# First layer's expert rows gathered and added inside the causal attention

### Which function is being tuned?

```python
def _L0_ffn_ref(x, Wr, Wg, Wu, Wd):          # 8 experts, 2 per token
    ...
    comb = jnp.zeros((N, E), x.dtype).at[tok, flat_idx].add(w_assign)
    g = jax.nn.silu(jnp.einsum('nh,eih->eni', xf, Wg))
    u = jnp.einsum('nh,eih->eni', xf, Wu)
    out_e = jnp.einsum('eni,ehi->enh', g * u, Wd)
    y = jnp.einsum('ne,enh->nh', comb, out_e)
    return y.reshape(Bb, Tt, Hh)

def _L1_xattn_ref(q, latent_kv, Wq, Wkv_expand, Wout):   # 16 heads of 32, 512 keys
    ...
    scores = jnp.einsum('bhqd,bhkd->bhqk', qh, kh) * inv_sqrt_d
    scores = jnp.where(causal, scores, jnp.finfo(scores.dtype).min)
    attn = jax.nn.softmax(scores, axis=-1)
    out = jnp.einsum('bhqk,bhkd->bhqd', attn, vh)
    out = out.transpose(0, 2, 1, 3).reshape(b, sq, H)
    return out @ Wout.T

x = x + _L0_xattn_ref(_layernorm(x, axis=-1), ctx_512, ...)
x = x + _L0_ffn_ref(_layernorm(x, axis=-1), ...)
x = x + _L1_xattn_ref(_layernorm(x, axis=-1), ctx_512, ...)
x = x + _L1_ffn_ref(_layernorm(x, axis=-1), ...)
```

### What was edited?

`combine` is gone. The attention gets the gathers and adds: the 8 of batch 0 in its prologue, ahead of all its other GpSimd and VectorE work (VectorE puts a split of the query weights behind every second add); the other 24 three at a time, issued by GpSimd at the heads of steps 0 to 7 and added by VectorE at the heads of steps 1 to 8. The row buffers lie where the split attention output will be, so the first write of that output waits for all adds; `variances` waits for the rows of its batch. The output weights' raw copy moves to the second half of the probability buffer, and their split moves from the prologue into steps 0 to 3. ScalarE splits the weights before it makes the deviations. Gates and slots are now allocated for the whole program.

```diff
-def combine(nc, t, g, m):
-    K = m.K
-    RING = 8
...
-        todo = [(tt, k) for tt in range(NT) for k in range(K)]
-
-        @block.gpsimd
-        def _(pool):
-            for n, (tt, k) in enumerate(todo):
-                if n >= RING:
-                    pool.wait_ge(added, n - RING + 1)
-                c = k * NT + tt
-                pool.indirect_dma_start(out=row[n % RING][:], out_offset=None, in_=m.y_dram,
-                                        in_offset=bass.IndirectOffsetOnAxis(ap=t.slot[:, c:c + 1], axis=0),
-                                        bounds_check=m.y_rows - 1, oob_is_err=False).then_inc(row_in[n % RING], 16)
-
-        @block.vector
-        def _(dve):
-            for n, (tt, k) in enumerate(todo):
-                c = k * NT + tt
-                dve.wait_ge(row_in[n % RING], 16 * (n // RING + 1))
-                if n:
-                    dve.wait_ge(added, n)
-                dve.scalar_tensor_tensor(out=t.x[:, tt, :], in0=row[n % RING][:], scalar=t.gate[:, c:c + 1], in1=t.x[:, tt, :],
-                                         op0=ALU.mult, op1=ALU.add).then_inc(added, 1)
-            dve.wait_ge(added, len(todo))
-
-
...
             dve.wait_ge(added, len(add_no))
 
 
-def causal_attention(nc, t, g):
+def causal_attention(nc, t, g, m):
     SC = float(np.float32(1.0) / np.sqrt(np.float32(HD)))
     GROUPS = B * NG
     UNITS = GROUPS * TB
...
     LAG = 2
     AT = [P * st * (st + 1) // 2 for st in range(TB + 1)]
     STEP = TB * P + HD
+    ROWS = 8
+    todo = [(tt, k) for tt in range(NT) for k in range(m.K)]
+    FIRST = TB * m.K
     with Scope(nc, "ca") as s:
+        row_in = [s.sem(f"row_in{r}") for r in range(ROWS)]
+        combined = s.sem("combined")
         wq_h, wq_l, wo_h, wo_l = (s.sb(n, [P, KD, D], F32R) for n in ("wq_h", "wq_l", "wo_h", "wo_l"))
         wk_h, wk_l, wv_h, wv_l = (s.sb(n, [P, D], F32R) for n in ("wk_h", "wk_l", "wv_h", "wv_l"))
         ctxT = s.sb("ctxT", [P, S])
...
         mask = s.sb("mask", [P, S])
         pt_h, pt_l = (s.sb(f"pt_{part}", [P, RING, S], F32R) for part in "hl")
         oT = s.sb("oT", [P, S])
-        oT_h, oT_l = (s.sb(f"oT_{part}", [P, NG, S], F32R) for part in "hl")
+        oT_parts = s.sb("oT_parts", [P, 2 * NG, S])
+        oT_h, oT_l = (oT_parts[:, i * NG:(i + 1) * NG, :].bitcast(F32R) for i in range(2))
+        row = [oT_parts[:, r, :] for r in range(ROWS)]
         raw = prob[:].rearrange("p a h w -> p (a h w)")
-        raw_q, raw_o = (raw[:, i * KD * D:(i + 1) * KD * D].rearrange("p (k d) -> p k d", d=D) for i in range(2))
-        raw_k, raw_v = (raw[:, (2 * KD + i) * D:(2 * KD + i + 1) * D] for i in range(2))
+        raw_q, raw_o = (raw[:, at:at + KD * D].rearrange("p (k d) -> p k d", d=D) for at in (0, GH * AT[TB]))
+        raw_k, raw_v = (raw[:, (KD + i) * D:(KD + i + 1) * D] for i in range(2))
         ps_s = [s.ps(f"ps_s{j}") for j in range(GH)]
         ps_t = [s.ps(f"ps_t{j}") for j in range(2)]
         ps_o = [s.ps(f"ps_o{j}") for j in range(2)]
...
         s_made, maxed, exped, recip, rows_made = (s.sem(n) for n in ("s_made", "maxed", "exped", "recip", "rows_made"))
         weighed, pad_put, o_split = (s.sem(n) for n in ("weighed", "pad_put", "o_split"))
         block = s.block()
+
+        def rows_at(v):
+            return range(FIRST + 3 * v, min(FIRST + 3 * v + 3, len(todo))) if v >= 0 else range(0)
 
         def begun(v, c):
             if c == 0 and v % TB == 0 and v < UNITS:
...
 
             def split_o(gr):
                 pool.wait_ge(emptied, use["r", gr] + 1)
+                if gr == 0:
+                    pool.wait_ge(combined, len(todo))
                 if gr >= NG:
                     pool.wait_ge(filled, use["y", gr // NG - 1, TB - 1] + 1)
                 pool.tensor_copy(oT_h[:, gr % NG, :], oT[:]).then_inc(o_split, 1)
                 pool.wait_ge(o_split, 2 * gr + 1)
                 pool.tensor_tensor(oT_l[:, gr % NG, :], oT[:], oT_h[:, gr % NG, :].bitcast(F32), ALU.subtract).then_inc(o_split, 1)
 
+            def gather_row(n):
+                tt, k = todo[n]
+                c = k * NT + tt
+                if n >= ROWS:
+                    pool.wait_ge(combined, n - ROWS + 1)
+                pool.indirect_dma_start(out=row[n % ROWS], out_offset=None, in_=m.y_dram,
+                                        in_offset=bass.IndirectOffsetOnAxis(ap=m.slot[:, c:c + 1], axis=0),
+                                        bounds_check=m.y_rows - 1, oob_is_err=False).then_inc(row_in[n % ROWS], 16)
+
+            for n in range(FIRST):
+                gather_row(n)
             split_ctx(0)
             pool.memset(pad_h[:].bitcast(F32), 0.0).then_inc(consts, 1)
             pool.memset(pad_l[:].bitcast(F32), 0.0).then_inc(consts, 1)
...
             pool.affine_select(out=mask[:, S - P:S], in_=mask[:, S - P:S], compare_op=ALU.is_ge, fill=-NEG, base=0,
                                pattern=[[-1, P]], channel_multiplier=1).then_inc(consts, 1)
             for v in range(LOOPS):
+                for n in rows_at(v):
+                    gather_row(n)
                 if v % TB == 0 and 0 <= v // TB - 1 < GROUPS:
                     make_rows(v // TB - 1)
                 if 0 <= v - 2 < HEADS:
...
                 gr, st, n = v // TB, v % TB, GH * v + j
                 w = (st + 1) * P
                 act.wait_ge(maxed, n + 1)
-                if gr >= 2:
+                if gr < 2:
+                    act.wait_ge(w_low, KD + 2 + gr * KD)
+                else:
                     act.wait_ge(filled, use["t", GH * (gr - 2) + j, TB - 1] + 1)
                     act.wait_ge(recip, gr - 1)
                 act.activation(prob[:, gr % 2, j, AT[st]:AT[st] + w], ps_s[j][:, 0:w], ACT.Exp, bias=nmin[:, n % 8:n % 8 + 1], scale=-1.0,
...
                 act.wait_ge(ln_var, b + 1)
                 act.activation(std[:], mv[:, :, 1], ACT.Sqrt, bias=t.ln_eps[:]).then_inc(ln_std, 1)
 
-            deviations(0)
             act.wait_ge(q_in, 16)
             for k in range(KD):
                 high_w(wq_h[:, k, :], raw_q[:, k, :])
-            for tt in range(TB):
-                high_hq(0, tt)
             act.wait_ge(kv_in, 32)
             high_w(wk_h[:], raw_k)
             high_w(wv_h[:], raw_v)
+            deviations(0)
+            for tt in range(TB):
+                high_hq(0, tt)
             high_q(0)
             high_k(0)
             act.wait_ge(o_in, 16)
-            for k in range(KD):
-                high_w(wo_h[:, k, :], raw_o[:, k, :])
-            act.wait_ge(w_low, 2 * KD + 2)
             for v in range(LOOPS):
+                if v < KD:
+                    high_w(wo_h[:, v, :], raw_o[:, v, :])
                 if v % 16 == 11 and v // 16 + 1 < B:
                     deviations(v // 16 + 1)
                 for c in range(TB):
...
                 dve.wait_ge(filled, use["y", b, tt] + 1)
                 dve.tensor_tensor(x_of(b, tt), bank("y", b, tt)[:], x_of(b, tt), ALU.add).then_inc(emptied, 1)
 
+            def add_row(n):
+                tt, k = todo[n]
+                c = k * NT + tt
+                dve.wait_ge(row_in[n % ROWS], 16 * (n // ROWS + 1))
+                if n:
+                    dve.wait_ge(combined, n)
+                dve.scalar_tensor_tensor(out=t.x[:, tt, :], in0=row[n % ROWS], scalar=m.gate[:, c:c + 1], in1=t.x[:, tt, :],
+                                         op0=ALU.mult, op1=ALU.add).then_inc(combined, 1)
+
             def variances(b):
+                dve.wait_ge(combined, FIRST * (b + 1))
                 for tt in range(TB):
                     dve.bn_stats(stats[:, tt, :], x_of(b, tt)).then_inc(ln_seq, 1)
                 dve.wait_ge(ln_seq, b * (TB + 1) + TB)
...
                     dve.wait_ge(filled, use[("h",) + before] + 1)
                 dve.tensor_scalar(hq[tt % 2][:], x_of(b, tt), mv[:, tt, 0:1], rstd[:, tt:tt + 1], ALU.subtract, ALU.mult).then_inc(hq_made, 1)
 
+            for n in range(FIRST):
+                add_row(n)
+                if n % m.K == m.K - 1:
+                    low_w(wq_l[:, n // m.K, :], raw_q[:, n // m.K, :], wq_h[:, n // m.K, :], n // m.K)
+            low_w(wk_l[:], raw_k, wk_h[:], KD)
+            low_w(wv_l[:], raw_v, wv_h[:], KD + 1)
             variances(0)
             inverse_deviations(0)
             put_hq(0, 0)
             put_hq(0, 1)
-            for k in range(KD):
-                low_w(wq_l[:, k, :], raw_q[:, k, :], wq_h[:, k, :], k)
             for tt in range(TB):
                 low_hq(0, tt)
                 if tt + 2 < TB:
                     put_hq(0, tt + 2)
-            low_w(wk_l[:], raw_k, wk_h[:], KD)
-            low_w(wv_l[:], raw_v, wv_h[:], KD + 1)
             low_q(0)
             low_k(0)
-            for k in range(KD):
-                low_w(wo_l[:, k, :], raw_o[:, k, :], wo_h[:, k, :], KD + 2 + k)
             dve.wait_ge(consts, 4)
             for v in range(LOOPS):
+                for n in rows_at(v - 1):
```

(11 more changed lines are left out.)

### What does the profiler show before the change?

One profiled execution on the slowest core, in us unless ns is written; L12 is line 12 of the kernel. 1 busy time (PEld: TensorE's weight loads), 2 busy tenths in 40 slices (PEclk: granted clock), 3 DMA queues, 4 the chain that ended last, 5 costly groups with the idle time before them and its releaser, 6 DMA issues. The chain is left out here.

```text
span 3081.5 us, 47970 instructions
## 1 busy us (share of the span) xinstructions
PE 2645.3 (86%) x16464; PEld 2227.2 (72%) x16464; DVE 2018.2 (65%) x3879; ACT 1593.1 (52%) x3448; POOL 1520.3 (49%) x1172
## 2 busy tenths in 40 slices
PE   6599999999999999966999178887875699999993
PEld 4388888878887888866999156666755588888882
DVE  2467766766677666635554456566655889989966
ACT  1366665656565666512342056555542277777740
POOL 0477767776777776603220411121110667777736
PEclk8799999999999999966999679999995799999997
DMA  9311111111111111014341500000002299999957
GB/s 375 116 42 45 56 46 62 63 46 45 56 56 45 45 54 37 28 69 143 135 139 65 163 5 4 1 4 1 1 37 84 99 316 345 346 334 344 340 187 215
DMA packets 107665, 354.06 MB, mean 115 GB/s; under 512 B 12464, under 2 KB 18224, under 8 KB 95536
## 3 DMA queue, kind: packets, MB, share of 16 engines
q1 hardware_dynamic: 75984, 221.62, 20.0%
q0 software_dynamic: 31456, 129.52, 12.5%
HBM read 286.61 MB, written 64.49 MB: 114 GB/s over the span
## 5 line engine op out<-in xcount | busy, mean ns | idle before, releaser
L377 POOL TENSOR_SCALAR la_prob<-la_prob,la_rsum 128x1024 f32<-128x1024 f32 x256 | 726.4, 2849 | 327.4 <-DVE la_rsum L637 327.1
L627 DVE TENSOR_TENSOR la_pt_l<-la_ps_t,la_pt_h 128x512 fp32r<-128x512 f32 x512 | 348.7, 686 | 129.4 <-ACT la_pt_h L541 125.3
L541 ACT CAST la_pt_h<-la_ps_t 128x512 fp32r<-128x512 f32 x512 | 296.3, 588 | 219.5 <-PE la_ps_t L460 219.5
L632 DVE TENSOR_REDUCE la_nmax<-la_ps_s 128x1 f32<-128x1024 f32 x256 | 306.6, 1219 | 99.2 <-PE la_ps_s L448 98.9
L548 ACT ACTIVATE la_prob<-la_ps_s,la_nmax 128x1024 f32<-128x1024 f32 x256 | 287.0, 1121 | 155.1 <-DVE la_nmax L632 146.8
L1629 DVE TENSOR_TENSOR ex_w_l<-moe_raw,ex_w_h 128x512 fp32r<-128x512 f32 x375 | 323.8, 918 | 50.7 <-ACT ex_w_h L1580 50.3
L460 PE MATMUL la_ps_t<-all_ident,la_prob 128*128 128x128 f32 x2048 | 313.4, 276 | 23.9 <-DVE la_pt_l L627 20.8
L476 PE MATMUL la_ps_o<-la_pt_h,la_kv_h 128*128 128x256 f32 x1024 | 329.5, 322 | 1.1 <-DVE la_pt_l L627 0.8
L460 PEld LDWEIGHTS la_ps_t<-all_ident,la_prob 128*128 128x128 f32 x2048 | 238.8, 141 | 88.5 <-issue 41.0
L477 PE MATMUL la_ps_o<-la_pt_l,la_kv_h 128*128 128x256 f32 x1024 | 288.6, 282 | 0.0
L478 PE MATMUL la_ps_o<-la_pt_h,la_kv_l 128*128 128x256 f32 x1024 | 288.1, 281 | 0.0
(11 more groups left out here) (333 smaller groups left out, 7172.7 us busy)
## 6 DMA issues: line engine op xcount, KB each, us to landing
y<-ex_y SPq DMA_DIRECT2D x146, 256.0 KB, 7.5
moe_raw<-in_wgu SPq DMA_DIRECT2D x33, 1024.0 KB, 6.0
la_mo<-out_weights SPq DMA_DIRECT2D x32, 1024.0 KB, 4.8
la_rec<-pair_weights SPq DMA_DIRECT2D x32, 640.0 KB, 3.9
moe_raw<-in_wd SPq DMA_DIRECT2D x33, 512.0 KB, 8.7
ex_wgu<-in_wgu SPq DMA_DIRECT2D x8, 1408.0 KB, 7.0
out_weights<-fold_mo SPq DMA_DIRECT2D x16, 512.0 KB, 4.5
xn<-rt_xn SPq DMA_DIRECT2D x32, 256.0 KB, 2.2
```

What stands on the lines that cost most here:

```text
L377: pool.tensor_scalar(prob[:, v % 2, a, d, :], prob[:, v % 2, a, d, :], rsum[:, n % 8:n % 8 + 1], None, ALU.mult).then_inc(normed, 1)
L541: act.copy(pt_h[:, n % RING, :], ps_t[m % 2][:]).then_inc(turn_high, 1)
L627: dve.tensor_tensor(pt_l[:, n % RING, :], ps_t[m % 2][:], pt_h[:, n % RING, :].bitcast(F32), ALU.subtract).then_inc(turn_low, 1)
L632: dve.tensor_reduce(nmax[:, n % 8:n % 8 + 1], ps_s[a][:], AX.X, ALU.max, negate=True).then_inc(maxed, 1)
```

### How long did it take before?

| | |
|---|---|
| median of 3 runs | 3087.33 us (3087.09 to 3088.63) |
| the profiled execution's own time | 3083.38 us |
| its span | 3081.5 us |
| TensorE busy | 2645.3 us (86%) |
| VectorE busy | 2018.2 us (65%) |
| ScalarE busy | 1593.1 us (52%) |
| GpSimd busy | 1520.3 us (49%) |
| mean granted TensorE clock | 0.926 |

### What happened to the run time?

Faster: a run takes 0.68% less time than it did.

The changed kernel takes 3067.36 us (median of 4 runs, 3062.41 to 3070.10) against 3087.98 us in the same comparison: ratio 0.9932, 95% interval 0.9914 to 0.9949, so 20.6 us less. The profiled execution took 3068.56 us, span 3066.5 us.

What follows compares the result with a forecast made beforehand. The stretch before the second layer's attention was taken as bound by GpSimd's gather issue, then the attention's prologue; 42 us won minus 9 us for adds in the stream gave 33 us less: 3054 us, range 3041 to 3066.

Steps and rivals of the forecast that it cites:

- the mechanism of the gain: Between expert results and second layer's attention: only 8 of 32 row gathers stay ahead, so the stream starts about 42 us earlier.
- the term for the adds in the stream: Heads of stream steps 1 to 8: 24 adds, 18 us of VectorE, only partly hidden, giving back about half, 9 us.
- The prologue, 42 us won: Attention's prologue: adds end near 1727, transposes come at about 1733 instead of 1776.01, so the stream starts about 42 us earlier.
- the weight loads beside the gathers: Attention's prologue: weight loads that now run beside the gathers may cost 1 or 2 us.
- the window that the forecast read: Profile window used for the stream's adds: VectorE busy 12.5 of 20 us, TensorE 16.7.
- GpSimd's gathers in its idle time: Stream steps: GpSimd's 24 gather issues fit its idle time; no cost entered the sum.
- The way to a slower kernel: First hundred microseconds: longer VectorE waits keep the clock at 0.5 to 0.83, giving 3096 us; slower had chance 0.02.

### Why was the prediction wrong in size?

The change makes the kernel 20.6 us faster. The forecast was 33 us, 3054 us with a range to 3066, and the measured 3067.36 us lies just outside it. The direction was right, and so was the mechanism of the gain; the step that failed is the term for the adds in the stream.

- **The prologue, 42 us won: about right, in part by luck.** With 8 rows instead of 32 ahead of the stream, the first transposes come 38.75 us earlier, counted from the last copy of the experts' results, and the first score extreme of unit 1 (a unit is one tile of 128 queries of one group; unit 1 is the stream's second) comes 41.0 us earlier. The forecast put the weight loads beside the gathers at 1 or 2 us. The first row alone landed and was added 4.3 us later than before (7.7 instead of 3.4 us after its issue); no run takes the loads away, so how much of this is theirs stays open. Three weight splits stood behind the last add, where the forecast counted two. The output weights' split, now outside the prologue, which the forecast did not count, gave about 1.5 us back: with the split put back, unit 1's first extreme came 48.7 instead of 47.2 us after the copy.
- **The 24 adds in the stream, about half hidden, 9 us lost: this step failed, by a factor of two.** With the output weights' split in the prologue in both kernels, the time from the first extreme of unit 1 to that of unit 9, which holds all the adds, was 62.9 us with the adds in the stream and 45.0 us with all rows ahead of it. The adds cost 17.9 us, and their busy time is 18.0 us: in sum nothing of them is hidden. This is the main cause of the miss; with 18 in place of 9 the forecast would have been 3063 us. The error was to read idle shares as room. VectorE was busy 12.5 of 20 us in the window that the forecast read, which lies behind these steps, and 28.7 of 45.6 us within them, the same share. But in three units of four an add at the head of a step stands between the second and the third score extreme of a unit, and VectorE takes its list in order. ScalarE's exponentials and TensorE's next scores wait behind it. In step 1 after the change this is read off directly: adds 2.46 us and a weight split behind them, ScalarE waiting 2.18 us for VectorE, TensorE 2.64 us for ScalarE, where the same scores had waited for nothing before. With that split put back into the prologue, the order alone is seen from the first extreme of unit 1 to that of unit 3, where the granted clock was 0.50 with and without the adds: six adds, 4.5 us, made 13.2 us out of 8.9. Over the whole stretch the clock was 0.73 with the adds and 0.87 without, and TensorE was busy 42.4 and 36.1 us; in the later units the length of the adds and the slower clock are not parted.
- **The split of the output weights in steps 0 to 3: not in the sum.** With no adds in the stream it costs 6.5 us over the same stretch (51.5 against 45.0 us), since VectorE there waits for ScalarE's half, which stands behind two exponentials. With the adds it costs only 1.7 us (64.6 against 62.9), because they run in that wait. With the adds' 17.9 us that makes 19.6 us over the 45.0; over the kernel before, 45.6 us, it is the 19.0 us given back.
- **GpSimd's gathers in its idle time: right.** With the adds one column wide and every gather left, the stretch was 53.9 us, 2.4 us over the 51.5 us with no row in the stream, and the narrow adds themselves take 5.2 us of VectorE.
- **The way to a slower kernel, a clock that stays low behind VectorE's waits: seen in kind.** The granted clock in the stretch fell from 0.84 to 0.74 and TensorE's busy time rose from 36.9 to 42.6 us. The runs put this behind the new work in the steps and not behind a cold start: with rows and split ahead, after an idle stretch of TensorE twice as long, it was 0.87. And 42 more adds in later steps, where the clock was 1.00, brought it to 0.87 and cost 35.6 us for about 32 us of VectorE. So a lower clock is part of the price, but the kernel did not become slower.

The sum from the runs: 41.0 us won by unit 1, 19.0 given back by unit 9, 22.0 left there, 21.1 at unit 63, 20.6 in the medians. That the gain would be larger with the adds in another place is only partly shown. With the three adds of a step moved from its head to places behind the extremes, one by one, the same stretch was 58.8 us. That is 5.8 us less than with the change and 7.3 us more than with no adds in the stream and the split left in the steps, for 18.6 us of adds: in that place over half was hidden, as the forecast had assumed for the heads of the steps. But unit 63 began only 4.4 us earlier, and the median of 3063.09 us (ratio to the kernel before 0.9912, 0.9896 to 0.9929) is not clear of the change's own. Adds in that place with the split back in the prologue were not run.

### What carries over to other kernels?

Before work is put into a software pipeline, ask not how idle its engine is but which two instructions it will stand between: here, where another engine waits for the next instruction, 24 adds cost their full length, 17.9 us, though the engine was busy only 63% of the time. Move an insertion behind the instruction that the loop waits for, and expect that even there only a part hides: here the adds cost 7.3 us there, against 13.1 us at the heads of the steps, with the output weights' split in the steps both times. An operation that needs a half from another engine carries that engine's order with it, so its wait has to be priced too.

### What did the runs show of the hardware?

VectorE's adds are slowed by some work of GpSimd and not by other. In the changed kernel's prologue, in the timeline:

```profile
1729.55 1.59 POOL L1792 TENSOR_TENSOR ca_ctx_l<-ca_ctxT,ca_ctx_h 128x512 fp32r<-128x512 f32 x1
1729.94 2.60 DVE L2127 SCALAR_TENSOR_TENSOR all_x<-ca_oT_parts,all_gate,all_x 128x512 f32<-128x512 f32 x2
...
1732.93 1.90 POOL L1833 MEMSET ca_pad_l<- 128x2176 f32 x1
1733.06 1.60 DVE L2127 SCALAR_TENSOR_TENSOR all_x<-ca_oT_parts,all_gate,all_x 128x512 f32<-128x512 f32 x2
```

Two adds took 2.60 us beside GpSimd's subtraction and 1.60 us beside its memset. In the kernel with 42 more adds the same is seen twice: an add of 0.69 us took 1.64 us beside a subtraction of GpSimd. The Trainium skill, "SBUF — State Buffer", section "SBUF: two separate sides", says that GpSimd and VectorE share a pair of ports under an exclusive lock, which a VectorE operation with two SBUF inputs meets only against a GpSimd operation that reads SBUF. The trace agrees: the adds have two such inputs, the subtraction reads SBUF, and the memset does not. Its cost here, about 1 us, was small beside the order of VectorE's list.
